# Cross-attention and ternary FFN on one core: the call order of 32 head pairs written out, in place of one loop body per engine

**Profile.** One profiled execution on the slowest core, in us unless ns is written; L12 is line 12 of the kernel. 1 busy time (PEld: TensorE's weight loads), 2 busy tenths in 40 slices (PEclk: granted clock), 3 DMA queues, 4 the chain that ended last, 5 costly groups with the idle time before them and its releaser, 6 DMA issues.

```text
span 298.8 us, 7732 instructions
## 1 busy us (share of the span) xinstructions
PE 275.0 (92%) x2185; PEld 247.5 (83%) x2185; DVE 268.4 (90%) x711; ACT 262.3 (88%) x1133; POOL 225.3 (75%) x356
## 2 busy tenths in 40 slices
PE   6898688999999899999998999999989989899994
PEld 6887577999888788888987988889878877789984
DVE  3788799999999999999999999999997999977884
ACT  2598989999999899999998999999988998973761
POOL 4686787767888778899887888888998766554662
PEclk9999999999999999999999999999999999999999
DMA  6999669697665576766769767566555966520004
GB/s 192 340 208 252 142 114 250 135 237 121 106 113 97 99 110 116 120 103 126 106 123 144 141 93 136 86 130 108 105 101 112 179 109 120 91 40 1 0 3 140
DMA packets 116075, 37.74 MB, mean 126 GB/s; under 512 B 106304, under 2 KB 115520, under 8 KB 116032
## 3 DMA queue, kind: packets, MB, share of 16 engines
q1 hardware_dynamic: 115744, 37.24, 63.0%
q10 hardware_dynamic: 288, 0.00, 0.1%
HBM read 9.96 MB, written 1.05 MB: 37 GB/s over the span
## 4 chain that ended last, share of the span: by engine, by line
DVE 21%; POOL 21%; PE 17%; DMA 15%; issue 12%; ACT 10%; SPq 2%; POOLq 0%; ACTq 0%; DVEq 0%
DMA T<-Wqr 5%; DVE Q L1497 4%; DMA TQ<-Q 4%; POOL rr L623 4%; POOL Pr L560 3%; DMA Wkr<-in_L_xattn_Wk 3%; POOL rr L635 3%; DVE nb L1509 3%; PE bS L1247 3%; POOL Pq L568 2%; DVE kn L1489 2%; DMA T<-Pq 2%; ACT Pr L823 2%; POOL wbig L608 2%; POOL Wor L610 1%
## 5 line engine op out<-in xcount | busy, mean ns | idle before, releaser
L823 ACT ACTIVATE Pr<-bS,nb 128x256 f32<-128x256 f32 x128 | 68.9, 624 | 0.1
L1509 DVE TENSOR_REDUCE nb<-bS 128x2 f32<-128x512 f32 x64 | 43.2, 677 | 0.9 <-PE bS L1065 0.8
L823 ACT ACTIVATION_READ_ACCUMULATOR Pr<-bS,nb 128x1 f32 x128 | 44.0, 357 | 0.0
L1063 PE MATMUL bO<-T,ch 128*128 128x256 f16 x128 | 35.0, 273 | 8.7 <-DVE Ol L1473 6.3
L1063 PE MATMUL bY<-WWh,Oh 128*128 128x256 f32 x128 | 39.3, 307 | 0.2 <-DVE Ol L1473 0.2
L635 POOL TENSOR_TENSOR rr<-sse,mhalf 128x4 f32<-128x4 f32 x32 | 37.4, 1169 | 2.7
L785 ACT ACTIVATE sqj<-bB 128x128 bf16<-128x128 f32 x128 | 37.4, 404 | 1.0 <-PE bB L1065 0.9
L836 ACT ACTIVATE Oh<-bO 128x256 fp32r<-128x256 f32 x64 | 33.3, 521 | 5.6 <-PE bO L1065 5.1
L560 POOL TENSOR_SCALAR Pr<-Pr,rs 128x256 f32<-128x256 f32 x64 | 31.7, 495 | 8.7 <-DVE rs L1516 3.9
L1063 PE MATMUL bS<-kh,TQ 128*128 128x256 f16 x128 | 35.1, 274 | 1.8 <-DMA TQ<-Q 1.6
L623 POOL TENSOR_TENSOR rr<-sse,mhalf 128x4 f32<-128x4 f32 x32 | 34.2, 1068 | 2.7
(11 more groups left out here) (230 smaller groups left out, 1129.9 us busy)
## 6 DMA issues: line engine op xcount, KB each, us to landing
Wqr<-in_L_xattn_Wq SPq DMA_DIRECT2D x8, 256.0 KB, 4.0
Wor<-in_L_xattn_Wo SPq DMA_DIRECT2D x2, 1024.0 KB, 7.7
Wkr<-in_L_xattn_Wk SPq DMA_DIRECT2D x8, 128.0 KB, 4.2
Wvr<-in_L_xattn_Wv SPq DMA_DIRECT2D x2, 512.0 KB, 6.9
WvT<-in_L_ffn_W_fc SPq DMA_DIRECT2D x1, 1024.0 KB, 6.3
Wor<-in_L_ffn_W_proj SPq DMA_DIRECT2D x1, 1024.0 KB, 5.4
out<-xn SPq DMA_DIRECT2D x4, 256.0 KB, 2.2
xt<-in_x SPq DMA_DIRECT2D x1, 768.0 KB, 7.6
```

Of the source, the lines that this page charges most:

```text
L823: last = act.activation(Pr[u][:, t, :], bS[u][:, t * SKV:(t + 1) * SKV], ACT.Exp, bias=nb[u][:, t:t + 1], scale=1.0, accum_out=su[u][:, t: ...
L1063: pe.matmul(dst, sth, mvh, start=start, stop=False, **kw)
L1509: dve.tensor_reduce(nb[u][:, :], bS[u][:, :].rearrange("p (t k) -> p t k", t=QT), AX.X, ALU.max, negate=True).then_inc(nb_done[u], 1)
```

**Old kernel.**

- median of 3 runs: 300.49 us (299.47 to 300.67)
- the profiled execution's own time: 300.61 us
- its span: 298.8 us
- PE busy: 275.0 us (92%)
- DVE busy: 268.4 us (90%)
- ACT busy: 262.3 us (88%)
- POOL busy: 225.3 us (75%)
- PE clock granted: 1.00

**Task.**

```python
x = x + xattn(layernorm(x), ctx, Wq, Wk, Wv, Wo, gq, gk)   # x (4, 256, 256), ctx (4, 256, 128), f32
x = x + ffn(layernorm(x), W_fc, W_proj)                    # W_fc (1024, 256), W_proj (256, 1024)

def xattn(h, c, ...):                     # 16 heads of 128
    q = rmsnorm((h @ Wq) per head, gq)
    k = rmsnorm((c @ Wk) per head, gk)
    v = (c @ Wv) per head
    attn = softmax(q @ k^T / sqrt(128))
    return (attn @ v) @ Wo

def ffn(h, W_fc, W_proj):
    w1, w2 = ternary(W_fc), ternary(W_proj)   # groups of 64: sign or 0, times the group's mean |w|
    a = square(relu(h @ w1^T))
    return rms_norm(a) @ w2^T
```

**Modification.** The loops over the middle steps are gone from all five engines, and all calls of the 32 steps are written out, each engine in an order in which no two steps need be alike. The calls before and behind the loops change their order as well. The functions called, their number and their operands are the same; the loops were already unrolled at build time, so no loop instruction goes away. One wait is added, in `t_scale`, on VectorE's own earlier result. The diff is cut to one stretch of each engine and the added wait.

```diff
@@ -464,53 +464,126 @@
+            turn_p(4, 1)
+            turn_p(5, 0)
+            turn_p(5, 1)
+            turn_q(8)
+            turn_p(6, 0)
+            turn_p(6, 1)
+            turn_q(9)
+            turn_p(7, 0)
+            turn_p(7, 1)
+            turn_p(8, 0)
+            turn_q(10)
+            turn_p(8, 1)
+            turn_q(11)
+            turn_p(9, 0)
+            turn_p(9, 1)
+            turn_q(12)
             load_ffn(1)
-            for i in range(HEAD, STEPS - 1):
-                if i == 17:
-                    turn_w(0)
-                if i + 2 < STEPS:
-                    turn_q(i + 2)
-                turn_p(i, 0)
-                turn_p(i, 1)
-                if i == 26:
-                    turn_w(1)
+            turn_p(10, 0)
+            turn_q(13)
+            turn_p(10, 1)
...
@@ -656,83 +729,191 @@
-            for i in range(HEAD, TAIL):
-                if i in W1_AT:
-                    w1_home(W1_AT.index(i))
-                norm_p(i)
-                split_p_hi(i)
-                query_norms(i + 3)
-                if i in CTX_AT:
-                    ctx_low(CTX_AT[i])
-                key_norms(i + 3)
-                if i in LN_AT:
-                    ln_rstd(LN_AT[i][1], LN_AT[i][0])
-                if i - 1 in T_AT:
-                    ternary(T_AT[i - 1])
-                if i + 1 in CTX_AT:
-                    ctx_scaled(CTX_AT[i + 1])
+            split_p_hi(3)
+            norm_p(4)
+            query_norms(7)
+            key_norms(7)
+            split_p_hi(4)
+            norm_p(5)
+            query_norms(8)
+            ternary(0)
+            split_p_hi(5)
+            key_norms(8)
+            norm_p(6)
+            ln_rstd(3, 2)
+            query_norms(9)
+            split_p_hi(6)
+            key_norms(9)
+            ctx_scaled(2)
+            norm_p(7)
...
@@ -905,105 +1086,330 @@
-            for i in range(HEAD, TAIL):
-                if i in CTX_AT:
-                    ctx_copy(CTX_AT[i])
-                square_q(i + 3)
-                o_hi(i - 1, 0)
-                p_hi(i)
-                if i + 3 in T_AT:
-                    ternary(T_AT[i + 3])
-                if i in T_AT:
-                    ternary_sign(T_AT[i])
-                square_k(i + 3)
-                k_hi(i + 2)
-                o_hi(i - 1, 1)
-                exps(i + 1, 0)
-                q_hi(i + 3)
-                exps(i + 1, 1)
-                if i + 1 in X_AT:
-                    x_hi(X_AT[i + 1])
+            o_hi(3, 0)
+            ternary(2)
+            q_hi(7)
+            exps(5, 0)
+            ternary_sign(0)
...
+            ternary_sign(1)
+            o_hi(3, 1)
+            square_q(8)
+            k_hi(7)
+            p_hi(5)
+            exps(5, 1)
+            o_hi(4, 0)
+            square_k(8)
+            exps(6, 0)
+            q_hi(8)
+            o_hi(4, 1)
+            ternary(3)
+            square_q(9)
+            exps(6, 1)
+            p_hi(6)
+            o_hi(5, 0)
+            square_k(9)
+            k_hi(8)
+            exps(7, 0)
+            o_hi(5, 1)
+            q_hi(9)
+            exps(7, 1)
+            ternary(4)
+            square_q(10)
+            p_hi(7)
+            k_hi(9)
+            o_hi(6, 0)
+            square_k(10)
+            exps(8, 0)
+            ternary(5)
+            q_hi(10)
+            o_hi(6, 1)
+            exps(8, 1)
+            p_hi(8)
+            square_q(11)
+            square_k(11)
+            o_hi(7, 0)
+            x_hi(3)
+            exps(9, 0)
+            square_q(12)
+            ternary_sign(2)
...
@@ -1288,155 +1694,353 @@
 
             warm(0)
             turn_ctx(0, bS[0][:, 0:KT * P])
+            spread_gains()
             warm(1)
+            turn_ctx(1, bS[1])
             turn_x(1)
+            turn_ctx(2, bS[0][:, KT * P:2 * KT * P])
             keys(0)
-            turn_ctx(1, bS[1])
-            spread_gains()
-            turn_ctx(2, bS[0][:, KT * P:2 * KT * P])
             turn_wv(0)
+            turn_wv(1)
             queries(0)
-            turn_wv(1)
+            queries(1)
+            wv_wo(0)
             keys(1)
+            wv_wo(1)
             turn_k(0)
-            queries(1)
+            wv_wo(2)
             turn_wv(2)
-            wv_wo(0)
             turn_wv(3)
-            wv_wo(1)
...
+            attend(3, 0)
             project(2, 1)
-            for i in range(HEAD, TAIL):
-                scores(i + 1, 0)
-                attend(i - 1, 0)
-                keys(i + 3)
-                turn_k(i + 2)
-                scores(i + 1, 1)
-                attend(i - 1, 1)
-                project(i - 1, 0)
-                queries(i + 4)
-                project(i - 1, 1)
-                if i + 1 in X_AT:
-                    turn_x(X_AT[i + 1])
+            scores(5, 0)
+            queries(8)
+            scores(5, 1)
+            attend(3, 1)
+            turn_k(7)
+            project(3, 0)
+            keys(8)
+            attend(4, 0)
+            project(3, 1)
+            scores(6, 0)
+            scores(6, 1)
+            queries(9)
+            attend(4, 1)
+            scores(7, 0)
+            project(4, 0)
+            attend(5, 0)
+            turn_k(8)
+            keys(9)
+            project(4, 1)
+            scores(7, 1)
+            attend(5, 1)
+            queries(10)
+            project(5, 0)
+            attend(6, 0)
+            turn_k(9)
+            scores(8, 0)
+            keys(10)
+            project(5, 1)
+            queries(11)
+            scores(8, 1)
+            attend(6, 1)
+            scores(9, 0)
+            project(6, 0)
+            keys(11)
+            scores(9, 1)
+            attend(7, 0)
+            turn_x(3)
+            queries(12)
+            attend(7, 1)
+            project(6, 1)
+            turn_k(10)
+            project(7, 0)
+            keys(12)
+            attend(8, 0)
+            turn_k(11)
+            scores(10, 0)
+            project(7, 1)
+            queries(13)
+            keys(13)
+            scores(10, 1)
+            attend(8, 1)
+            turn_k(12)
+            project(8, 0)
+            scores(11, 0)
+            attend(9, 0)
+            scores(11, 1)
+            project(8, 1)
+            keys(14)
+            queries(14)
+            turn_k(13)
+            attend(9, 1)
+            project(9, 0)
+            scores(12, 0)
+            scores(12, 1)
+            keys(15)
+            attend(10, 0)
+            turn_k(14)
+            project(9, 1)
@@ -1558,6 +2162,8 @@
             def t_scale(c):
                 w2x = slot(c)
                 dve.wait_ge(t_wb, c + 1)
+                if c >= 1:
+                    dve.wait_ge(t_scr, c)
                 dve.tensor_reduce(gsum[:, :], w2x, AX.X, ALU.add).then_inc(t_sum, 1)
                 if c >= 2:
                     dve.wait_ge(t_done, c - 1)
...
@@ -1663,222 +2269,524 @@
-            for i in range(HEAD, TAIL):
-                k_norm(i + 2)
-                q_lo(i + 2)
-                recip(i, 1)
-                if i in LN_AT:
-                    ln_first(*LN_AT[i])
-                if i in X_AT:
-                    x_lo(X_AT[i])
-                maxes(i + 1, 0)
-                if i in LN_AT:
-                    ln_second(*LN_AT[i])
-                rescale(i)
-                if i in T_AT:
-                    t_scale(T_AT[i])
-                if i - 2 in LN_AT:
-                    ln_norm(*LN_AT[i - 2])
-                o_lo(i - 1, 0)
-                p_lo(i)
-                maxes(i + 1, 1)
-                split_p_lo(i)
-                o_lo(i - 1, 1)
-                if i - 1 in T_AT:
-                    t_compare(T_AT[i - 1])
-                k_lo(i + 2)
-                recip(i + 1, 0)
-                if i % PAIRS == 0 and i >= PAIRS:
-                    residual(i // PAIRS - 1)
+            k_lo(6)
...
+            x_lo(3)
+            recip(8, 1)
+            t_scale(3)
+            recip(9, 0)
+            rescale(8)
+            maxes(9, 1)
+            k_norm(11)
+            o_lo(7, 1)
+            t_compare(3)
+            k_lo(10)
+            split_p_lo(8)
+            q_lo(11)
+            maxes(10, 0)
+            k_norm(12)
+            p_lo(9)
+            o_lo(8, 0)
+            recip(9, 1)
+            k_lo(11)
+            rescale(9)
+            residual(0)
+            maxes(10, 1)
+            split_p_lo(9)
+            recip(10, 0)
+            o_lo(8, 1)
+            q_lo(12)
+            recip(10, 1)
+            maxes(11, 0)
+            k_norm(13)
+            ln_first(0, 5)
...
```

More of the change, by code:

```diff
@@ L466, in _ @@
             load_k(0)
-            load_k(1)
             load_ctx(0)
@@ new lines, in _ @@
+            attend(9, 0)
[12 more added lines that the diff above has]
+            project(9, 1)
+            queries(15)
+            attend(10, 1)
+            project(10, 0)
+            attend(11, 0)
+            scores(13, 0)
+            project(10, 1)
```

(388 more changed lines are left out.)

895 lines of the change are left out of this document (656 added, 239 removed).

**Estimate beforehand.** The prediction took ScalarE to limit the middle and TensorE the tail, with only idle time to win: 300.5 us less 2.0 and 0.5 (middle), 1.0 (head) and 0.3 (tail) gives 296.7 us, 8 in 10 between 292.8 and 301.0.

**After the run.** Slower: a run takes 0.98% more time than it did.

The changed kernel takes 303.27 us (median of 17 runs, 301.33 to 307.18) against 299.82 us for the kernel before in the same sessions (17 runs, 298.90 to 302.72). The ratio is 1.0098, with a 95% interval of 1.0072 to 1.0124: the change is slower by 1.0%. Some executions of either kernel fell into a slower state of the chip, and the ratios here leave them out, so that a ratio can differ a little from that of the medians. The profiled execution took 304.03 us and its span is 302.2 us, 3.4 us more than before.

The account below looks back on a forecast made before the run.

Parts of the forecast that it names:

- What bounds the kernel: Middle steps, 60 to 249 us: ScalarE is the limit, busy 183.41 of 189 us; its 5.6 us idle caps any gain.
- 1.0 us from the head: From 20 to 60 us: second queries and folding of Wv*Wo brought forward win 1.0 us of ScalarE's 3.2 us idle.
- 2.5 us from the middle: From 60 to 249 us: 2.0 us back around the batch changes, 0.5 us of the other 2.6 us of ScalarE's idle.
- The cause that it named for the old dips: Three slices near batch changes, 3.0 us idle: the next batch's first project waits behind the residual ending the loop body.
- The way to a slower time that the prediction named: Middle steps: uneven order makes one engine wait, 0.15 us more in each of 23, 302.0 us; chance of slower 0.21.
- Tail and added wait: Tail, limited by TensorE with the same matmuls: 0.3 us won; added wait in t_scale: no visible cost.

**Why the prediction was wrong: the idle time of the head was not free.**

The prediction was 296.7 us, in a range of 292.8 to 301.0 us; the kernel took 303.27 us, 1.0% more than before (0.7% to 1.2%). The sign was wrong and the time lies outside the range.

**The main cause** is the new order of the calls ahead of the old loops, the filling of the pipeline. With this order alone, and the middle and the tail as before, the kernel took 304.8 us against 300.0 us, 1.45% more (0.9% to 2.0%), so it is enough by itself for the whole loss. In the changed kernel TensorE does 35.3 us of work from 40 to 81 us where it did 39.1 us, and is 2.5 us behind at 81 us, of the 3.4 us by which the span grows; with the new head alone it does 35.2 us there. That the loss is the same one in both kernels is read from these equal figures; the place at step 4 where the new head meets the old middle, which the changed kernel lacks, could have a loss of its own. The reverse run, the new middle between the old head and tail, can't confirm it: it took 313.3 us, with losses at the places where the orders meet.

**Where the sum went wrong.** It forecast 3.8 us less, and the span grew by 3.4 us. By TensorE's work, of these 7.2 us the head makes 3.5 us (2.5 us lost up to 81 us, where 1.0 us was to be won), the middle 3.2 us (0.7 us lost from 81 to 249 us, where 2.5 us were to be won) and the tail and the rest 0.5 us. (The middle of the prediction began at 60 us; the loss from 60 to 81 us is counted with the head, since it is there with the new head alone too.)

**What bounds the kernel: right, as far as it went.** The prediction held that ScalarE limits the middle, busy 183.4 of 189 us, and that a new order can only win idle time there. It did not draw the other side: a stretch with so little slack has little to win back a loss with. With the new head in front of the old middle, every step from 8 to 25 ended 2.5 to 4.0 us late. It isn't a law, though: in the changed kernel with five pairs of the transpose queue swapped, outputs 3.7 us late at step 8 were 1.8 us late at step 31, in the one execution that was profiled.

**1.0 us from the head: the step that failed.** The prediction counted idle time of ScalarE from 20 to 60 us and took calls that move forward for time won. Of that idle time 0.5 us did go (3.2 to 2.6 us), but ScalarE did 0.5 us less in the first 20 us, for which the prediction counted nothing, and at 60 us it had done the same 48.2 us of work as before. TensorE did 33.4 us of work in the first 40 us against 32.1 us, VectorE 30.9 against 29.2 us. TensorE's lead was calls such as the first scores of step 2, the first `attend` of step 0 and the last folding of weights; the queries and keys reached step 4 in both kernels. The outputs of step 0 still end 2.0 to 2.6 us early. At 60 us the lead is gone (50.7 against 50.9 us of work), the outputs of step 2 end 0.9 to 2.0 us late and those of step 4 3.1 to 4.3 us late, and from 60 to 81 us ScalarE does 1.6 us and TensorE 2.3 us less work than before, ScalarE's loss all of it from 74 us on. In this stretch the new order of TensorE puts the queries of step 7 ahead of the second `project` of step 1 and the second `attend` of step 2, where the old order has them behind. ScalarE waits for the turned queries of step 5 before it writes those of step 6, and where the new head stands alone VectorE waits 2.6 us behind that. The term should have been about -2.5 us (a loss), read at 81 us.

**2.5 us from the middle: the dips went, the time did not.** Three slices near the changes of batch, with 3.0 us of ScalarE's idle time, were to give back 2.0 us, and the rest of the middle 0.5 us. In the three slices the idle time did fall, to 0.7 us. But ScalarE's idle time from 60 to 249 us grew from 5.6 to 8.0 us, in new dips at 74 us (1.6 us), 123 us (1.0 us), 151 us (1.1 us), 165 us (1.1 us) and 207 us (1.5 us), where turned probabilities or turned queries land late. The step took the removal of one dip for a gain in time; an order that removes it also moves the waits. The cause that it named for the old dips is not what the trace has: there TensorE doesn't wait in `project` behind `residual` but in `attend` for the low part of an output (1.1, 1.1 and 1.3 us). The place of `residual` on VectorE, which could delay that part, was not measured on its own.

**Which call of the head does it: open.** Only the calls of the first 40 us in the new order made 302.2 us against 299.6 us (0.4% to 1.1% more), so by the ratios they carry about half of the head's loss (0.8% of 1.45%); the seam at 40 us, where the old order goes on and TensorE waits 2.9 us, is part of that, and so is a granted clock of 0.96 from 40 to 81 us. Putting the second probability tiles of steps 3 and 4 ahead of the queries of steps 6 and 7 in the changed kernel gave 304.2 us, no gain. With the new head alone, putting three of ScalarE's calls of step 4 back in the old order, so that the wait for the turned queries went, gave 302.9 us against 299.6 us (1.3% more), not clear of the 1.45% without it. The loss is that of the order as a whole, as far as these runs tell.

**The way to a slower time that the prediction named: partly right, wrong in place and price.** It was that turned queries queued behind turned probabilities make one engine wait, with 0.15 us in each middle step and 302.0 us in all. In the trace the queue does hold back ready probability tiles at five steps, by 2.8 to 4.5 us each. With those five swapped in the changed kernel it took 302.3 us against 300.0 us, 0.4% to 1.1% more than before, so by the times they are no clear part of the loss (0.2%, with intervals that overlap). The same holds put into the kernel before cost 19.5 us, 3.9 us each on average. A part of that may be TensorE's granted clock, 0.95 from 60 to 249 us where it was 1.00. So the price of a hold depends on the orders around it: the new engines' orders leave room for it, the old ones do not.

**Tail and added wait.** The tail was to give 0.3 us. From 249 us to the end TensorE idles 5.3 us before (49.8 - 19.76 - 24.71) and 5.4 us after (53.2 - 19.62 - 28.23): nothing. The added wait in `t_scale` was not timed by itself; all changed kernels here have it. The traces speak against a cost: VectorE never stood idle before the 16 reductions that follow it, and in the kernel before with the wait and the five holds the outputs up to step 9, ahead of the first hold, ended 0.3 to 0.4 us earlier than without.

The Trainium skill, Trainium Architecture — The Big Picture, section Inside one NeuronCore, says that each engine has its own instruction stream and that they synchronize only through semaphores. The traces agree, and show what follows for a change of order: at step 15 a probability tile that stood ready at 149.5 us was issued 4.5 us later, at 154.0 us, behind a query transpose whose queries were ready only at 152.6 us.

**What to carry to other kernels.**

In a pipeline with a nearly saturated middle, judge the filling by when each step's output ends, and for several steps, not by how busy the engines are or by the first output alone; here TensorE was 1.3 us of work ahead at 40 us and the first step's output 2.6 us early, and yet TensorE was 2.5 us behind at 81 us. And the orders of the engines and of a DMA queue form one whole: the transpose queue alone made even again, nearly its old order, cost 6 us more than the change itself, so parts of such a change are to be tested in whole stages, on all engines, with an eye on the seams.

**What the runs showed that I had not expected.**

One inversion in the transpose queue of the old kernel costs 3.9 us on average, more than half of a middle step of 7.3 us (outputs of steps 8 and 16 end at 105.5 and 163.7 us, 58.2 us for 8 steps), and hardly any of it is won back in the steps behind. And two executions with the same calls up to step 26 differ: with the new head in front of the old middle, once with the old tail and once with the new, step 25 was 2.5 us late in one kernel and 4.0 us in the other, which is the size of what a single profile can't tell apart here.
